# Odd chunks' signs stored negated, and their S made from the masked words by one shift-and-mask

### What does this kernel compute?

```python
Wh = einsum(x, W)                          # per head: values
f1, f2 = Wh . a1, Wh . a2                  # one number per node and head
e = leaky_relu(f1[i] + f2[j], 0.2)         # 4096 x 4096 logits per head
e = where(adj > 0, e, NEG)
out = softmax(e) @ Wh
x = layernorm(x + act(out))                # act: none or elu
```

### Which lines change?

The sign bytes of odd chunks are stored with the opposite sign (scale −1 on ScalarE's input, and the prepared f2 of odd chunks negated). An odd chunk's byte is then 0xFF where the sum is positive, and its S is `(y << 6) & bits of beta` on the int16 words, with beta's bf16 bits kept as an int32 column; a 0x01 byte or a zero leaves none of these bits. T of odd chunks is still made from the shifted `w` for three of the four pairs, now as `>= 256`; for the fourth no `w` is made, and ScalarE makes T from the low bytes of `y` with a positive factor. `w` has one buffer instead of two. A `y` may be written again after the odd chunk's S (and for the fourth after ScalarE's T), and S has one semaphore per chunk of the round.

```diff
-        w = [sb(f"w{b}", [P, IB], I16) for b in range(2)]
+        w = sb("w", [P, IB], I16)
@@ scalar engine
             def signs(m, s, jq, k):
-                act.wait_ge(w_ready[k], ONE + R)
+                act.wait_ge(s_ready[2 * k + 1], ONE + R)
+                if k == PAIRS - 1:
+                    act.wait_ge(t_ready[1], ONE + HALF * R)
                 for byte in range(2):
-                    nc.scalar.activation(sign_byte[k][:, 1 - byte, :], f1b[s][:, 0, :], ACT.Sign,
+                    nc.scalar.activation(sign_byte[k][:, 1 - byte, :], f1b[s][:, 0, :], ACT.Sign, scale=1.0 - 2.0 * byte,
                                          bias=f12[:, U * jq + 2 * k + byte, bass.ds(H + h, 1)]).then_inc(y_ready[k], 1)
             def t_part(m, jq):
-                act.wait_ge(w_ready[PAIRS - 1], ONE + R + 1)
+                act.wait_ge(z_ready[PAIRS - 1], ONE + R + 1)
                 act.wait_ge(t_used[1], ONE + HALF * R + HALF - 1)
-                nc.scalar.activation(T[1][:, :], low_byte[(PAIRS - 1) % 2], ACT.Relu, scale=ndelta[:, U * jq + u, bass.ds(h, 1)])\
+                nc.scalar.activation(T[1][:, :], sign_byte[PAIRS - 1][:, 0, :], ACT.Relu, scale=delta[:, bass.ds(jq, 1), bass.ds(h, 1)])\
@@ vector engine
             def shift(m, jq, k):
-                if k == 1:
-                    dve.wait_ge(t_ready[1], ONE + HALF * R)
-                nc.vector.tensor_scalar(w[k % 2][:, :].bitcast(I32), y[k][:, :].bitcast(I32), 8, -16711936,
-                                        ALU.logical_shift_left, ALU.bitwise_and).then_inc(w_ready[k], 1)
+                if k < PAIRS - 1:
+                    if k > 0:
+                        dve.wait_ge(t_ready[1], ONE + HALF * R + k)
+                    nc.vector.tensor_scalar(w[:, :].bitcast(I32), y[k][:, :].bitcast(I32), 8, -16711936,
+                                            ALU.logical_shift_left, ALU.bitwise_and).then_inc(w_ready, 1)
             def low_part(m, jq, k):
-                dve.wait_ge(w_ready[k], ONE + m * ROUNDS + jq + 1)
-                matrices(m, jq, 2 * k + 1, w[k % 2][:, :])
+                dve.wait_ge(s_used[1], ONE + n)
+                nc.vector.tensor_scalar(S[1][:, :].bitcast(I16), y[k][:, :], 6, betabits[:, PAIRS * jq + k, bass.ds(h, 1)],
+                                        ALU.logical_shift_left, ALU.bitwise_and).then_inc(s_ready[u], 1)
+                if k < PAIRS - 1:
+                    dve.wait_ge(w_ready, ONE + (PAIRS - 1) * R + k + 1)
+                    dve.wait_ge(t_used[1], ONE + n)
+                    nc.vector.tensor_scalar(T[1][:, :], w[:, :], 256.0, beta[:, U * jq + u, 1, bass.ds(h, 1)],
+                                            ALU.is_ge, ALU.mult).then_inc(t_ready[1], 1)
@@ in the preparation of each layer, once
+            nc.vector.tensor_scalar(f2_odd, f2_odd, -1.0, None, ALU.mult).then_inc(rf_step, 1)
-            nc.vector.tensor_scalar(ndelta[:, :, 0:H], beta[:, :, 1, 0:H], -1.0, None, ALU.mult).then_inc(rf_step, 1)
+            nc.vector.tensor_copy(betabits[:, :, 0:H], beta[:, :, :, :].bitcast(I16)
+                                  .rearrange("p (q k) s h -> p q k s h", k=2)[:, :, 1, 0, 0:H]).then_inc(rf_step, 1)
+            nc.vector.tensor_copy(delta[:, :, 0:H], beta[:, :, :, :].rearrange("p (q k) s h -> p q k s h", k=8)[:, :, 7, 1, 0:H])\
+                .then_inc(rf_step, 1)
```

More of the change, by code:

```diff
@@ L153, in load_and_prepare @@
     H, D = lay.H, lay.D
-    f12, beta, ndelta, rowf = cols
+    f12, beta, betabits, delta, rowf = cols
     G = 4
@@ L429, in _ @@
             nc.vector.tensor_scalar(f2.bitcast(I32), f2.bitcast(I32), 1, None, ALU.bitwise_or).then_inc(rf_step, 1)
+            dve.wait_ge(rf_step, ONE + 7)
+            f2_odd = f12[:, :, H:2 * H].rearrange("p (q k) h -> p q k h", k=2)[:, :, 1, :]
+            nc.vector.tensor_scalar(f2_odd, f2_odd, -1.0, None, ALU.mult).then_inc(rf_step, 1)
             dve.wait_ge(beta_ready, ONE + 1)
-            nc.vector.tensor_scalar(ndelta[:, :, 0:H], beta[:, :, 1, 0:H], -1.0, None, ALU.mult).then_inc(rf_step, 1)
+            nc.vector.tensor_copy(betabits[:, :, 0:H], beta[:, :, :, :].bitcast(I16)
+                                  .rearrange("p (q k) s h -> p q k s h", k=2)[:, :, 1, 0, 0:H]).then_inc(rf_step, 1)
+            nc.vector.tensor_copy(delta[:, :, 0:H], beta[:, :, :, :].rearrange("p (q k) s h -> p q k s h", k=8)[:, :, 7, 1, 0:H])\
+                .then_inc(rf_step, 1)
         @block.scalar
@@ L1085, in attend @@
         sign_byte = [t[:, :].bitcast(I8).rearrange("p (i k) -> p k i", k=2) for t in y]
-        low_byte = [t[:, :].bitcast(I8).rearrange("p (i k) -> p k i", k=2)[:, 1, :] for t in w]
         v_loaded, v_last_loaded = sem("val_loaded"), sem("val_last_loaded")
@@ L1091, in attend @@
         z_ready = [sem(f"z_ready{k}") for k in range(PAIRS)]
-        w_ready = [sem(f"w_ready{k}") for k in range(PAIRS)]
-        s_ready = [sem(f"s_ready{b}") for b in range(2)]
+        w_ready = sem("w_ready")
+        s_ready = [sem(f"s_ready{u}") for u in range(U)]
         t_ready = [sem(f"t_ready{b}") for b in range(2)]
@@ L1096, in attend @@
         t_used = [sem(f"t_used{b}") for b in range(2)]
-        act_t_done = sem("act_t_done")
         acc_read, sum_ready, rden_ready = sem("acc_read"), sem("sum_ready"), sem("rden_ready")
@@ L1206, in masked @@
                     .then_inc(z_ready[k], 1)
[L1208 to L1217, removed]
@@ L1219, in high_part @@
-            def high_part(m, jq, k):
-                dve.wait_ge(z_ready[k], ONE + m * ROUNDS + jq + 1)
-                matrices(m, jq, 2 * k, y[k][:, :])
+            def high_part(m, jq, k):
+                h, R, u = m // NIB, m * ROUNDS + jq, 2 * k
+                n = HALF * R + k
+                dve.wait_ge(z_ready[k], ONE + R + 1)
+                dve.wait_ge(s_used[0], ONE + n)
+                nc.vector.tensor_scalar(S[0][:, :], y[k][:, :], 256.0, beta[:, U * jq + u, 0, bass.ds(h, 1)],
+                                        ALU.is_ge, ALU.mult).then_inc(s_ready[u], 1)
+                dve.wait_ge(t_used[0], ONE + n)
+                nc.vector.tensor_scalar(T[0][:, :], y[k][:, :], 0.0, beta[:, U * jq + u, 1, bass.ds(h, 1)],
+                                        ALU.is_lt, ALU.mult).then_inc(t_ready[0], 1)
@@ new lines, in low_part @@
+            def low_part(m, jq, k):
+                h, R, u = m // NIB, m * ROUNDS + jq, 2 * k + 1
+                n = HALF * R + k
+                dve.wait_ge(s_used[1], ONE + n)
[6 more added lines that the diff above has]
+                                            ALU.is_ge, ALU.mult).then_inc(t_ready[1], 1)
@@ L1309, in sums @@
                     n = HALF * R + u // 2
-                    for k, (M, ready, used) in enumerate(((S, s_ready, s_used), (T, t_ready, t_used))):
-                        pe.wait_ge(ready[u % 2], ONE + n + 1)
+                    for k, (M, used) in enumerate(((S, s_used), (T, t_used))):
+                        if k == 0:
+                            pe.wait_ge(s_ready[u], ONE + R + 1)
+                        else:
+                            pe.wait_ge(t_ready[u % 2], ONE + n + 1)
                         for c in range(CB):
@@ L1727, in gat_kernel @@
         rowf = sb("rowf", [P, NC, 16], F32)
-        ndelta = sb("ndelta", [P, NC, 8], F32)
+        betabits = sb("betabits", [P, NC // 2, 8], I32)
+        delta = sb("delta", [P, NC // 8, 8], F32)
         loops = sb("loops", [P, 2 * P], I16)
@@ L1731, in gat_kernel @@
         ident_bf = sb("ident_bf", [P, P], BF16)
-        cols = (f12, beta, ndelta, rowf)
+        cols = (f12, beta, betabits, delta, rowf)
         made = ctx.enter_context(nc.semaphore("ident_made"))
```

### Where does the old version spend its time?

One profiled execution on the slowest core, in us unless ns is written; L12 is line 12 of the kernel. 1 busy time (PEld: TensorE's weight loads), 2 busy tenths in 40 slices (PEclk: granted clock), 3 DMA queues, 4 the chain that ended last, 5 costly groups with the idle time before them and its releaser, 6 DMA issues. The chain is left out here.

```text
span 4565.9 us, 200816 instructions
## 1 busy us (share of the span) xinstructions
PE 3933.8 (86%) x85794; PEld 3517.1 (77%) x85794; DVE 3914.8 (86%) x6165; ACT 3201.8 (70%) x2276; POOL 238.2 (5%) x104
## 2 busy tenths in 40 slices
PE   6979999999998679999999999586999999998680
PEld 3459989898998338999989998433999999998350
DVE  7889999999999879999999999795777777776657
ACT  4569989999997339999999999443655556554421
POOL 1310000000000240000000000042000000000000
PEclk9989999999999899999999999797999999999775
DMA  8941011101110641111111100353010010100625
GB/s 323 375 167 46 24 37 32 46 28 37 37 37 9 224 173 44 37 37 42 28 37 32 46 28 23 110 203 122 14 40 29 21 49 18 51 18 9 221 95 218
DMA packets 264766, 361.52 MB, mean 79 GB/s; under 512 B 79713, under 2 KB 178017, under 8 KB 252417
## 3 DMA queue, kind: packets, MB, share of 16 engines
q1 hardware_dynamic: 260480, 352.42, 22.6%
q10 hardware_dynamic: 4224, 8.39, 0.5%
HBM read 242.35 MB, written 118.42 MB: 79 GB/s over the span
## 5 line engine op out<-in xcount | busy, mean ns | idle before, releaser
L1165 ACT ACTIVATE y<-f1b,f 128x2048 int8<-128x2048 f32 (+1 forms) x1536 | 2492.3, 1707 | 99.3 <-DVE w L1227 67.5
L1316 PE MATMUL acc<-val,S 128*128 x40960 | 1841.9, 202 | 52.5 <-issue 15.0
L1316 PE MATMUL acc<-val,T 128*128 x40960 | 1786.8, 200 | 1.3 <-ACT T L1172 1.3
L1316 PEld LDWEIGHTS acc<-val,S 128*128 128x128 bf16 x40960 | 1656.3, 99 | 103.2 <-issue 88.8
L1316 PEld LDWEIGHTS acc<-val,T 128*128 128x128 bf16 x40960 | 1627.3, 99 | 1.8 <-issue 1.6
L1205 DVE TENSOR_TENSOR y<-y,mask 128x1024 int32<-128x1024 int32 (+1 forms) x768 | 798.2, 1039 | 37.0 <-ACT y L1165 36.9
L1172 ACT ACTIVATE T<-w,ndelta 128x2048 bf16<-128x2048 int8 (+1 forms) x192 | 328.4, 1711 | 544.3 <-PE acc L1316 367.8
L1212 DVE TENSOR_SCALAR S<-y,beta 128x2048 bf16<-128x2048 int16 (+1 forms) x768 | 506.7, 660 | 172.2 <-PE acc L1316 172.0
L1216 DVE TENSOR_SCALAR T<-y,beta 128x2048 bf16<-128x2048 int16 (+1 forms) x768 | 507.4, 661 | 134.7 <-PE acc L1316 134.3
L1212 DVE TENSOR_SCALAR S<-w,beta 128x2048 bf16<-128x2048 int16 (+1 forms) x768 | 504.8, 657 | 0.6 <-PE acc L1316 0.6
L1227 DVE TENSOR_SCALAR w<-y 128x1024 int32<-128x1024 int32 (+1 forms) x768 | 455.9, 594 | 0.0
(11 more groups left out here) (189 smaller groups left out, 2105.9 us busy)
## 6 DMA issues: line engine op xcount, KB each, us to landing
adj_raw<-in_adj SPq DMA_DIRECT2D x64, 1024.0 KB, 7.8
values<-vh SPq DMA_DIRECT2D x64, 520.0 KB, 3.0
val<-values SPq DMA_DIRECT2D x64, 520.0 KB, 3.9
f1b<-f_rows SPq DMA_DIRECT2D x32, 1024.0 KB, 5.2
attended<-part SPq DMA_DIRECT2D x48, 512.0 KB, 3.3
values<-vh SPq DMA_DIRECT2D x32, 516.0 KB, 2.7
val<-values SPq DMA_DIRECT2D x16, 1032.0 KB, 5.4
x<-in_x SPq DMA_DIRECT2D x16, 1024.0 KB, 8.9
```

The costliest lines, as they stand in the source:

```text
L1165: nc.scalar.activation(sign_byte[k][:, 1 - byte, :], f1b[s][:, 0, :], ACT.Sign, bias=f12[:, U * jq + 2 * k + byte, bass.ds(H + h, 1)]).the ...
L1316: last = nc.tensor.matmul(acc[:, c // CPB, at:at + D1], M[u % 2][:, c * P:(c + 1) * P], val[:, U * jq + u, v0:v0 + D1], start=False, stop= ...
```

### How fast was the old version?

| what | value |
|---|---|
| median of three runs | 4569.95 us |
| profiled execution: its time, its span | 4567.74 us, 4565.9 us |
| busy over the span | PE 3933.8, DVE 3914.8, ACT 3201.8, POOL 238.2 us |
| first attention stage (8 heads), window 350 to 1250 us | PE 844.14, DVE 885.46, ACT 834.77 us busy of 900 |
| second (8 heads), window 1900 to 2700 us | PE 748.02, DVE 786.59, ACT 739.71 us busy of 800 |
| third (4 heads), window 3200 to 4100 us | PE 854.42, DVE 654.70, ACT 524.11 us busy of 900 |
| granted TensorE clock in each of the three windows | 0.97 |

### What happened to the run time?

Run time stayed within half a per cent, down by 0.18%.

The changed kernel takes 4561.85 us against 4569.45 us before (medians of 20 runs each): a ratio of 0.9982, 95% interval 0.9975 to 0.9989. That is 7.6 us, where 58 were forecast, and outside the range of 4488 to 4545 us.

The account below looks back on a forecast made before the run. VectorE was taken to pace the eight-head stages, with ScalarE and TensorE capping the gain: of 2.4 us removed a block, 1.8 would show, leaving 71.4 us; by 32 blocks 58 us off, 4510 us, range 4488 to 4545.

Parts of the forecast that it names:

- 58 were forecast: Eight-head stages: 1.8 us a block saved over 32 blocks, 58 us off, giving 4510 us.
- The removed work: VectorE, eight-head stages: one 0.60 us shift fewer per round, 2.4 us a block, about 77 us over 32 blocks.
- The four-head stage: VectorE waits for TensorE there, 135.3 us before one group alone, so work saved there buys nothing.
- The new S: VectorE, S of odd chunks: still one tensor_scalar over 2048 int16, taken at 746 ns like the old form.
- The prediction's way to the slower side: VectorE's new S near 1217 ns, not 746: 5.1 us a block, 163 us slower, about 4735 us; chance of slower 0.11.
- The longer hold of y: y held until S is made, about 1.8 us longer; harmless, as ScalarE returns to it most of a round later.
- the cap by the other engines: Eight-head blocks: ScalarE's some 68 us and TensorE's 68.7 us plus a pause cap the gain; 71.4 us a block expected.
- A second term: Eight-head blocks: of 2.4 us VectorE work removed per block, 1.8 us was expected to show in the time.
- TensorE's 68.7 us and its pause: TensorE, per eight-head block: busy 68.7 us, plus a pause of unstated length while its sums are read.
- the block of 73.23 us: Eight-head stages: a block of four rounds repeats every 73.23 us, read from ScalarE's T at 1198.92 and 1272.15.
- The preparation added to each layer: Extra preparation in each layer; the prediction's text names no cost for it.

### Why was the prediction wrong?

The main cause of the measured outcome: ScalarE was tied to TensorE by a shared T buffer. In each round ScalarE makes eight passes of signs and one of the eight T matrices that TensorE reads, VectorE the other seven; a block of the eight-head stages has four rounds. In the changed kernel three of them last 17.05 us, because ScalarE has nine passes of 1.9 us in each, and only the round at the block's start can get shorter. There ScalarE stood 2.9 us until TensorE had read the buffer that its T goes into, and so could not work ahead to make up for its slower rounds. With a third T buffer and nothing else changed the kernel took 4530.27 us instead of 4561.85.

- The removed work, one of four shifts of VectorE in each round, was priced rightly at 0.60 us a shift: they are 148 instead of 196 in 900 us of the first stage, at 682 ns each as before. VectorE is busy 75 us less over the span, near the 77 forecast, but by luck: about 51 us of it lie in the eight-head stages, which the 77 were meant for. The four-head stage stayed bound by TensorE, as forecast.
- The new S was priced at 746 ns and measured 748, with a per-partition int32 operand and int16 in and out. The prediction's way to the slower side, in which the new S runs near the 1217 ns of the int32 AND and the kernel takes about 4735 us, didn't happen. "VectorE: DVE Perf Modes" of the Trainium skill, in the section on the perf-mode tier table, gives `tensor_scalar` on 2048 bf16 elements its fastest mode, 693 ns, and on fp32 1227 ns; the 748 ns lie near the first, though for another type and operation. "DVE: scalar operands, raw-bit mode, write accounting and state across instructions", section "Scalar operands", says that a bf16 pointer scalar costs the same as an fp32 one; here bf16 and int32 cost alike, 746 and 748 ns, though in different operations.
- The longer hold of y (the tile of signs, kept until S is made) was said to be harmless, and no run shows a cost of it. ScalarE waits 2.1 us for it at a block's start, but as the trace has it would otherwise wait that long for its T. With the one shift put back, and everything else of the change kept, the kernel took 4573.12 us against 4569.43 before, a ratio of 1.0008 (0.9998 to 1.0017).
- The step that failed is the cap by the other engines, "ScalarE needs nine passes of about 1.9 us a round, some 68 us a block", from which it expected 71.4 us a block. It compared sums over a block, as if ScalarE could spend its idle 5 us of the block's start in the other three rounds. It can't: it needs 17.05 us in each of them, VectorE after the change some 16.3, and the shared buffer let it come no further ahead. A block took 73.42 us, against 73.67 before. Runs with less work show it from both sides. Half a sign pass less on ScalarE in those rounds brought the changed kernel to 4523.75 us and left the kernel before at 4568.34, so before the change ScalarE had slack, and after it none that it could use. With the third T buffer the same cut brought only 2.8 us.
- A second term was too large: of VectorE's 2.4 us a block, 1.8 were expected in the time. With the third buffer, so without ScalarE's limit, putting the shift back cost 40.5 us, 1.3 us a block. The rest is not there to be had as long as TensorE works as it does. In the kernel with the third buffer a round takes TensorE 16.55 us, of which it is busy 16.42, where VectorE needs some 16.3. The prediction's own terms said so: TensorE's 68.7 us and its pause, which takes 3.0, make 71.7 us a block, more than the 71.4 forecast. Even without the main cause the kernel stood near 4530 us, 20 us above the 4510 forecast.
- A smaller slip is the block of 73.23 us from which the forecast counted down: that was one block, and the average of 14 is 73.67.
- The preparation added to each layer was put at nothing. In the traces, one of each kernel, the changed kernel gains some 11 us in its 32 eight-head blocks, and from the last reciprocal of one stage to the first of the next it takes 324.4 and 350.3 us where the kernel before takes 319.9 and 348.1, some 7 us more. Whether that is the preparation isn't shown; the first of these stretches varies between 321 and 327 us among the changed kernel's variants.

So of 77 us of removed VectorE work about 37 could not show because TensorE is next in line, about 32 were lost to the tie between ScalarE and TensorE, and some 8 reach the time. The 32 are measured. The 37 are what is left over, and their cause is read from one trace: no run took work off TensorE. A third buffer for S and T on VectorE's side wasn't tried either; with TensorE idle for 0.13 us of 16.55, there is little for it to win in these rounds.

### What carries over to other kernels?

When three engines are within a few per cent of each other, compare them round by round and not by their sums over a block: an engine that idles at one place can use that time elsewhere only if its buffers let it run ahead. Before taking work off the busiest engine, look at the second one's waits in the trace, and ask which buffer ends them; here one more T tile of 4 KB per partition brought four times what the removed instruction had brought (31.6 against 7.6 us). A cut of the second engine's work, in the kernel before and after, tells cheaply which of the two states one is in.

### What did the runs show of the hardware?

TensorE's pause of 3.0 us at a block's start is followed by slow matmuls. The prediction doesn't name them, though TensorE's busy time that it went by holds them. The windows of the changed kernel, first about the same place one block earlier (us, busy us of PE, PEld, DVE, ACT and POOL, granted clock as a share of 2.4 GHz, DMA share, GB/s):

```profile
372.44:375.94 3.50, 3.40 (x61) 3.38 (x62) 2.55 (x3) 3.50 (x3) 0.00 (x0) 0.50 0.00 0
...
442.50:445.40 2.90, 0.00 (x0) 0.00 (x0) 2.59 (x4) 2.90 (x3) 0.00 (x0) 1.00 0.49 120
446.00:449.50 3.50, 3.46 (x63) 3.44 (x64) 2.50 (x3) 3.50 (x3) 0.00 (x0) 0.54 0.71 293
449.60:453.70 4.10, 4.10 (x131) 4.06 (x128) 3.78 (x6) 2.80 (x2) 0.00 (x0) 0.99 0.00 0
```

In the 3.5 us after the pause the granted clock is 0.54, so nearly all of it at 1.2 GHz: 63 matmuls in 3.46 us, 55 ns each, against 131 in 4.10 us, 31 ns each, afterwards. That costs about 1.5 us at this block's start. The transfers that run at the same time (0.71 of the DMA engines' time) are not the cause: one block earlier there are none, and 61 matmuls take as long, at a granted clock of 0.50. The kernel before has such a slow stretch as well: its first two passes after the same pause take 1.83 and 1.50 us from start to start, where later ones take 1.0. It is part of the 22 us that the round at a block's start takes, and of VectorE's wait of 1.0 us there.
